# Loop branches announced ahead, and a new order of loads and set-up in the first phase of a graph and expert kernel

**Trace summary.** One profiled execution on the slowest core, in us unless ns is written; L12 is line 12 of the kernel. 1 busy time (PEld: TensorE's weight loads), 2 busy tenths in 40 slices (PEclk: granted clock), 3 DMA queues, 4 the chain that ended last, 5 costly groups with the idle time before them and its releaser, 6 DMA issues.

```text
span 3735.1 us, 61631 instructions
## 1 busy us (share of the span) xinstructions
PE 3512.6 (94%) x20023; PEld 2987.2 (80%) x20023; DVE 2560.8 (69%) x6516; ACT 2149.2 (58%) x3525; POOL 747.9 (20%) x793
## 2 busy tenths in 40 slices
PE   7877888749999999999999999999999999999999
PEld 5666766638888888888888888888888888888888
DVE  6546777647667667776776677767677767677675
ACT  2443444416666666666666666666666666666666
POOL 3435333131112111211121112111111211121110
PEclk9998999959999999999999999999999999999999
DMA  7545555321111111111111111111111111111110
GB/s 193 179 160 146 150 151 143 105 61 35 29 37 50 30 29 41 47 29 30 41 46 30 29 48 40 29 30 51 36 30 29 55 33 29 30 56 31 29 24 13
DMA packets 192309, 222.41 MB, mean 60 GB/s; under 512 B 58141, under 2 KB 166515, under 8 KB 191995
## 3 DMA queue, kind: packets, MB, share of 16 engines
q1 hardware_dynamic: 133194, 125.73, 11.9%
q0 software_dynamic: 28800, 85.56, 7.6%
q10 hardware_dynamic: 30000, 7.07, 0.9%
HBM read 154.97 MB, written 63.32 MB: 58 GB/s over the span
## 4 chain that ended last, share of the span: by engine, by line
PE 78%; issue 1%; DVE 1%; POOL 0%; DMA 0%; ACT 0%; ACTq 0%; DVEq 0%; POOLq 0%
PE e_u L1445 48%; PE e_y L1477 24%; PE e_misc L1395 2%; PE e_misc L1420 1%; PE e_misc L1414 1%; PE e_misc L1407 1%; PE e_misc L1434 1%; PE e_misc L1426 0%; POOL e_gat L1163 0%; PE e_misc L1386 0%; POOL e_gad L1163 0%; DMA e_gad<-h_table,e_targets 0%; PE e_misc L1380 0%; PE e_misc L1381 0%; DVE e_xin L1280 0%
## 5 line engine op out<-in xcount | busy, mean ns | idle before, releaser
L1209 ACT ACTIVATE e_h<-e_u,bn_shift,bn_scale 128x512 f32<-128x512 f32 (+1 forms) x1280 | 986.8, 771 | 1066.5 <-PE e_u L1445 1066.4
L1341 DVE TENSOR_TENSOR e_h_lo<-e_h,e_h_hi 128x512 fp32r<-128x512 f32 (+1 forms) x1280 | 920.2, 725 | 800.0 <-ACT e_h_hi L1209 751.8
L1209 ACT ACTIVATE e_h_hi<-e_u,bn_shift,bn_scale 128x512 fp32r<-128x512 f32 (+1 forms) x1280 | 976.0, 762 | 0.0
L1477 PE MATMUL e_y<-Wo_hi,e_h_hi 128*128 128x256 f32 x2512 | 709.4, 282 | 1.0 <-DVE e_acc L1358 1.0
L1477 PE MATMUL e_y<-Wo_lo,e_h_hi 128*128 128x256 f32 x2512 | 701.8, 279 | 0.0
L1477 PE MATMUL e_y<-Wo_hi,e_h_lo 128*128 128x256 f32 x2512 | 700.8, 279 | 0.0
L1358 DVE SCALAR_TENSOR_TENSOR e_acc<-e_y,e_share,e_acc 128x256 f32<-128x256 f32 x1256 | 526.8, 476 | 49.2 <-PE e_y L1477 48.6
L1445 PE MATMUL e_u<-e_z_hi,fW_hi 128*128 128x512 f32 (+1 forms) x1280 | 515.4, 403 | 20.6 <-issue 20.4
L1154 POOL TENSOR_TENSOR e_rstd<-e_vare,eps_half 128x4 f32<-128x4 f32 x40 | 57.1, 1428 | 2280.3 <-DVE e_vare L1296 2280.3
L1445 PE MATMUL e_u<-e_h_hi,fW_hi 128*128 128x512 f32 (+1 forms) x1280 | 513.5, 401 | 0.0
L1445 PE MATMUL e_u<-e_z_lo,fW_hi 128*128 128x512 f32 (+1 forms) x1280 | 503.2, 393 | 0.0
(11 more groups left out here) (199 smaller groups left out, 4281.0 us busy)
## 6 DMA issues: line engine op xcount, KB each, us to landing
h_table<-hrow POOLq DMA_DIRECT2D x40, 528.0 KB, 3.8
g_own<-h_table SPq DMA_DIRECT2D x20, 1056.0 KB, 10.3
h_table<-g_res SPq DMA_DIRECT2D x20, 1032.0 KB, 7.5
e_own<-h_table SPq DMA_DIRECT2D x40, 516.0 KB, 3.9
xin<-in_x SPq DMA_DIRECT2D x39, 512.0 KB, 3.7
e_xin<-in_x SPq DMA_DIRECT2D x39, 512.0 KB, 5.0
out<-e_acc SPq DMA_DIRECT2D x39, 512.0 KB, 3.2
stage_fW<-in_L_ffn_W ACTq DMA_DIRECT2D x16, 256.0 KB, 7.5
```

The costliest lines, as they stand in the source:

```text
L1209: ins = nc.scalar.activation(o[:, c, 0:w], up[l][:, c, 0:w], ACT.Relu, bias=shift[l][:, e, c:c + 1], scale=scale[l][:, e, c:c + 1])
L1341: nc.vector.tensor_tensor(h_lo[l][e % 2][:, c, 0:w], h[l][:, c, 0:w], h_hi[l][e % 2][:, c, 0:w].bitcast(F32), ALU.subtract).then_inc(lo_re ...
L1477: ins = nc.tensor.matmul(yp[:, j, :], hh[:, c, j * P:(j + 1) * P], ww[:, e, c, :], start=(n == 0), stop=(n == len(terms) - 1))
```

**Starting point.**

| | before |
|---|---|
| median of three runs | 3735.45 us |
| the profiled execution, its own time | 3737.77 us |
| its span | 3735.1 us |
| mean granted clock of TensorE | 0.981 |
| TensorE busy, all phases | 3512.6 us (94%) |
| first product with W1 begins | 50.72 us |
| last product with W1 ends | 274.65 us |
| first VectorE instruction of the second phase | 282.39 us |
| edge starts known to SyncE (first window transfer) | 27.66 us |
| batch-norm set-up on GpSimd, first to last instruction | 28.97 to 38.15 us |

**Reference program.**

```python
def gat_conv(x, src, dst, W, a_s, a_d, b, heads, ch):
    h = (x @ W).reshape(-1, heads, ch)
    al_s = jnp.einsum('nhc,hc->nh', h, a_s)
    al_d = jnp.einsum('nhc,hc->nh', h, a_d)
    e = jax.nn.leaky_relu(al_s[src] + al_d[dst], 0.2)
    m = jax.ops.segment_max(e, dst, num_segments=N)
    ex = jnp.exp(e - m[dst])
    denom = jax.ops.segment_sum(ex, dst, num_segments=N)
    alpha = ex / denom[dst]
    out = jax.ops.segment_sum(alpha[:, :, None] * h[src], dst, num_segments=N)
    return out.reshape(-1, heads * ch) + b

# every node also gets an edge to itself
h1 = relu(gat_conv(layernorm(x), src, dst, W1, as1, ad1, b1, 4, 64))
x  = x + gat_conv(h1, src, dst, W2, as2, ad2, b2, 1, 256)
y  = layernorm(x)
w  = softmax(y @ Wr + br)                       # 8 experts
h  = relu(bn(einsum('bfd,edh->bfeh', y, fW1) + fb1))
h  = relu(bn(einsum('bfeh,ehk->bfek', h, fW2) + fb2))
out = x + einsum('bfed,fe->bfd', einsum('bfeh,ehd->bfed', h, Wo) + bo, w)
```

**Modification.**

- x is loaded by ScalarE four groups ahead, from `evac_zT`, instead of by SyncE; the first four loads are issued by SyncE before anything else of weight. SyncE's loop has only the window transfers left.
- Expert weights are staged one expert at a time through one buffer, in the loop. The high and low parts of the second and third weight are both made in the last group of a turn.
- Only what W1 needs is set up before the loop, in pieces between the steps of the edge count. The set-up of W2, the router, the biases and the batch norms (now transposed by TensorE, then computed by GpSimd) comes after the loop.

```diff
-def ring(eng, count, front, back, slots=2):
+def ring(eng, count, front, back, slots=2, spare=0):
...
-    turns = (count - 1) // slots
+    turns = (count - 1) // slots - spare
     if turns > 1:
-        with eng.Fori(1, turns) as k:
+        with eng.bass.Fori(1, turns, engines=[eng.engine], hint_back_edge=True) as k:
...
-        stage = {n: sb(ctx, f"stage_{n}", [P, NE, KD, FH]) for n in wh}
+        stage = {n: sb(ctx, f"stage_{n}", [P, KD, FH]) for n in wh}
...
+        def load_x(eng, i, b):
+            if isinstance(i, int) and i == last:
+                eng.dma_start(xin[b][0:TAIL // SUPER], row_view(x, i, TAIL)).then_inc(x_loaded[b], 16)
+            else:
+                eng.dma_start(xin[b][:], row_view(x, i)).then_inc(x_loaded[b], 16)
...
         @block.sync
         def _(sp):
+            load_x(sp, 0, 0)
...
+            for i in range(1, 4):
+                load_x(sp, i, i)
...
-            def load(i, b, k):
-                wait_count(sp, z_ready, i - 3)
...
-            ring(sp, NSUPER, load, fill_windows, 4)
+            ring(sp, NSUPER, lambda i, b, k: None, fill_windows, 4)
...
         @block.gpsimd
...
             def back(i, b, k):
                 store_before(i, b, k)
-                if in_loop(k) and b > 0:
-                    low_part(k - 1, b - 1)
+                if in_loop(k) and b in (2, 3):
+                    for q in (0,) if b == 2 else (1, 2):
+                        low_part(k - 1, q)

             ring(pool, NSUPER, power, back, 4)
+            pool.wait_ge(bn_ready, 1)
...
         @block.scalar
...
+            def load_stage(e):
+                act.wait_ge(stage_used, e * len(names) + 1)
+                for name in names:
+                    act.dma_start(stage[name][:], v[name][bass.ds(e, 1)].rearrange("e (k p) n -> p (e k) n", p=P)).then_inc(stage_loaded, 16)
...
             def evac_zT(i, b, k):
                 act.wait_ge(zTp_ready, i + 1)
+                if not (isinstance(i, int) and i + 4 > last):
+                    load_x(act, i + 4, b)
                 wait_count(act, h_ready, (i - 1) * SUPER)
                 nc.scalar.activation(zT[b % 2][:], zTp[b % 2][:], ACT.Copy).then_inc(zT_ready, 1)
...
-                if in_loop(k) and b < len(names):
-                    high_part(k - 1, b)
+                if in_loop(k) and b == 0:
+                    load_stage(k - 1)
+                if in_loop(k) and b in (2, 3):
+                    for q in (0,) if b == 2 else (1, 2):
+                        high_part(k - 1, q)
...
+            ring(act, NSUPER, evac_zT, evac_h, 4, 1)
...
         @block.vector
...
+            for c in range(EARLY):
+                count_before(c)
+            dve.wait_ge(pe_set, 1)
+            nc.vector.tensor_copy(W1T[:].rearrange("p a b c -> p (a b c)"), set_p[:]).then_inc(att_ready, 1)
...
         @block.tensor
...
             ring(pe, NSUPER, transpose_z, project, 4)
+            pe.wait_ge(params_loaded, PARAMS)
+            pe.wait_ge(starts_ready, 1)
+            turn(W2x, KHID, D // P)
+            pe.wait_ge(bn_loaded, 160)
+            for l in range(2):
+                nc.tensor.transpose(cnt_p[:, l * 5 * NE * KH:(l + 1) * 5 * NE * KH], bn_rows[:, l, :], ident[0:5 * NE * KH, 0:5 * NE * KH])
+            pe.wait_ge(att_ready, 5)
...
             if turns > 1:
-                with eng.Fori(1, turns) as k:
+                with eng.bass.Fori(1, turns, engines=[eng.engine], hint_back_edge=True) as k:
...
             turns = (NSUPER - 4) // 2
-            with eng.Fori(1, turns) as k:
+            with eng.bass.Fori(1, turns, engines=[eng.engine], hint_back_edge=True) as k:
```

More of the change, by code:

```diff
@@ L212, in phase_edges_and_layer1 @@
         W2T = sb(ctx, "W2T", [P, KHID, D // P, P])
-        stage = {n: sb(ctx, f"stage_{n}", [P, NE, KD, FH]) for n in wh}
+        stage = {n: sb(ctx, f"stage_{n}", [P, KD, FH]) for n in wh}
         Wr_sb = sb(ctx, "Wr_sb", [P, KD, NE])
         bo_all = sb(ctx, "bo_all", [2 * QUAD + NE, D])
-        bn = {n: sb(ctx, f"bn_{n}", [P, NE, KH]) for n in
-              ("fb1", "g1", "be1", "m1", "v1", "fb2", "g2", "be2", "m2", "v2")}
+        bn_names = (("fb1", "g1", "be1", "m1", "v1"), ("fb2", "g2", "be2", "m2", "v2"))
+        bn_rows = sb(ctx, "bn_rows", [5 * NE * KH, 2, P])
+        bn_cols = sb(ctx, "bn_cols", [P, 2, 5 * NE * KH])
+        bn = {n: bn_cols[:, l, q * NE * KH:(q + 1) * NE * KH].rearrange("p (e c) -> p e c", c=KH)
+              for l in range(2) for q, n in enumerate(bn_names[l])}
         bnt = sb(ctx, "bnt", [P, NE, KH])
@@ L222, in phase_edges_and_layer1 @@
         set_p = ps(ctx, "set_p", [P, 512])
[L224 to L227, removed]
+        ends_loaded, W1_loaded, params_loaded, bn_loaded, bn_ready = (
+            S(n) for n in ("ends_loaded", "W1_loaded", "params_loaded", "bn_loaded", "bn_ready"))
+        stage_loaded, stage_used = S("stage_loaded"), S("stage_used")
+        const_ready, pairs_ready, list_stored = (S(n) for n in ("const_ready", "pairs_ready", "list_stored"))
         before_ready, before_used, counted, falls_ready, starts_ready = (
@@ L233, in phase_edges_and_layer1 @@
         h_stored = [S(f"h_stored{b}") for b in range(4)]
-        stats_seen, var_ready, rstd_ready, z_ready, zTp_ready, zT_ready, h_ready, hrow_ready = (
-            S(n) for n in ("stats_seen", "var_ready", "rstd_ready", "z_ready", "zTp_ready", "zT_ready", "h_ready", "hrow_ready"))
+        var_ready, rstd_ready, z_ready, zTp_ready, zT_ready, h_ready, hrow_ready = (
+            S(n) for n in ("var_ready", "rstd_ready", "z_ready", "zTp_ready", "zT_ready", "h_ready", "hrow_ready"))
         stage_split, dve_chain, pool_chain = S("stage_split"), S("dve_chain"), S("pool_chain")
         last = NSUPER - 1
+        EARLY = ECOLS // 4
         names = list(wh)
-        split_in_loop = min(NE, (NSUPER - 1) // 4 - 1)
+        split_in_loop = NE
         assert split_in_loop == (NSUPER - 1) // 4 - 1
@@ L244, in phase_edges_and_layer1 @@
         expert = lambda t, e: t[:, bass.ds(e, 1)].rearrange("p o k n -> p (o k n)")
-        PARAMS = 16 * (KD + KHID + 2 * HEADS + 2 * (D // P) + 7)
+        PARAMS = 16 * (KHID + 2 * (D // P) + 7)
+        def load_x(eng, i, b):
[3 more added lines that the diff above has]
+                eng.dma_start(xin[b][:], row_view(x, i)).then_inc(x_loaded[b], 16)
         block = ctx.enter_context(nc.Block())
@@ L250, in _ @@
         def _(sp):
+            few = ctx.enter_context(nc.allow_non_contiguous_dma(reason='vectors of parameters, once'))
+            load_x(sp, 0, 0)
             sp.wait_ge(const_ready, 1)
@@ L257, in _ @@
                          v["dst"][1 + body:E].rearrange("(p c) -> p c", p=1)).then_inc(ends_loaded, 16)
-            sp.dma_start(edge_list[E:E + TILE, :].rearrange("(o e) t -> o e t", o=1), pad[:]).then_inc(list_stored, 16)
-            def load(i, b, k):
-                wait_count(sp, z_ready, i - 3)
[L262 to L266, removed]
@@ L268, in fill_windows @@
-            def fill_windows(i, b, k):
[L269 to L273, removed]
+            sp.wait_ge(att_ready, 1)
+            for h in range(HEADS):
+                c, r = h * CH // P, h * CH % P
+                sp.dma_start(att[r:r + CH, c, HEADS + h:HEADS + h + 1],
+                             v["ad1"][h:h + 1, :].rearrange("o c -> c o")).then_inc(W1_loaded, 16)
@@ new lines, in _ @@
+            for i in range(1, 4):
+                load_x(sp, i, i)
+            sp.dma_start(edge_list[E:E + TILE, :].rearrange("(o e) t -> o e t", o=1), pad[:]).then_inc(list_stored, 16)
+            sp.wait_ge(pairs_ready, 1)
+            sp.dma_start(edge_list[0:E, :].rearrange("(p c) t -> p c t", c=ECOLS), pairs[:]).then_inc(list_stored, 16)
+            for k in range(KHID):
+                sp.dma_start(W2x[:, k, 0:D], v["W2"][k * P:(k + 1) * P, :]).then_inc(params_loaded, 16)
+            for s, a in enumerate((v["as2"], v["ad2"])):
+                for k in range(D // P):
+                    sp.dma_start(att2[:, k, s:s + 1], a[0:1, k * P:(k + 1) * P].rearrange("o c -> c o")).then_inc(params_loaded, 16)
@@ new lines, in _ @@
+            sp.dma_start(v["b1_col"][:], v["b1"].rearrange("(k c) -> c k", c=P)).then_inc(params_loaded, 16)
+            sp.dma_start(v["b2_row"][:], v["b2"].partition_broadcast(P)).then_inc(params_loaded, 16)
+            sp.dma_start(v["br_row"][:], v["br"].partition_broadcast(P)).then_inc(params_loaded, 16)
+            sp.wait_ge(att_ready, 2)
+            for n in range(3):
+                sp.dma_start(bo_all[n * QUAD:n * QUAD + NE, :], v["bo"]).then_inc(params_loaded, 16)
+            sp.dma_start(Wr_sb[:], v["Wr"].rearrange("(k p) e -> p k e", p=P)).then_inc(params_loaded, 16)
@@ L274, in fill_windows @@
+            for l in range(2):
+                for q, name in enumerate(bn_names[l]):
+                    sp.dma_start(bn_rows[q * NE * KH:(q + 1) * NE * KH, l, :],
```

(135 more changed lines are left out.)

**Outcome.** Run time went up by 2.0%.

The kernel after takes 3813.19 us (median of four runs, 3812.09 to 3814.25) against 3736.82 us for the kernel before on the same chip: ratio 1.0204, 95% interval 1.0186 to 1.0222. It is 76 us slower; 52 us faster had been forecast.

The account below looks back on a forecast made before the run. SyncE was taken to bound the first phase and TensorE the third. Gains of 30 us (first phase), 17 (third) and 5 (second) summed to 52 us, giving 3683 us, range 3665 to 3707.

Parts of the forecast that it names:

- SyncE bounds the first phase with x and window transfers by turns, 5.7 us a group, and taking x away frees it: First phase: SyncE issues x and four window transfers by turns, one group every 5.7 us, while VectorE waits for x.
- Its window transfers alone cost 4.8 us a group: First phase: without x, SyncE's windows cost about 4.8 us a group from 28 us on, ending near 222 us.
- TensorE's groups then take 5.0 us, 4.44 us of its own and 0.6 us for ScalarE's new work: First-phase loop: 4.44 us plus 0.3 for x issue and 0.3 for weight issues and paired splits; end near 237 us.
- The phase's tail grows by 8 us, from the batch-norm set-up now behind the loop: After the first-phase loop: exposed batch norms and W2 set-up widen the gap from 7.7 to about 16 us.
- First product near 37 us: First phase's start: VectorE enters the loop near 28 us, not 34; the first product begins near 37 us, not 50.72.
- Announced branches take 17 us off the third phase and 5 off the second: Closing branches: announcing them takes 17 of 20.4 us of TensorE's issue waits off the third phase, 5 us off the second.
- The other side: ScalarE becomes the bound at 6.5 us a group: First phase: ScalarE bounds with x and weight issues, announcements gain nothing, 3765 us; chance of slower 0.03.
- 30 had been forecast: Whole first phase: gain of 30 us, after a loop gain of 38 and a longer gap to the next phase.

**Why the prediction was wrong: a hand-over moved into one group.**

The main cause: in the kernel after GpSimd makes the low part of a weight in the same group in which ScalarE makes the high part; before, it did so one group later. ScalarE makes the high part behind the four copies of the group's products, and GpSimd's next `rstd` stands behind the low part, so z, and TensorE with it, waits for the group in hand to be finished. TensorE waited 16 times, 89.0 us, for z in the loop of the first phase. With ScalarE's high part alone moved one group earlier, and nothing else changed, that wait was 13.4 us and the kernel took 3715.65 us instead of 3813.19. With the hand-over alone moved into one group in the kernel before, it took 3867.02 us against 3738.15. Both directions show it.

Step by step:

- "SyncE bounds the first phase with x and window transfers by turns, 5.7 us a group, and taking x away frees it." Right for x: past 60 us VectorE waited 65.1 us for x before (which the rows of SyncE's issues that were cited do not show), and not at all after. But SyncE was freed of less than the sum said. "Its window transfers alone cost 4.8 us a group" was read from eight transfers in 9.61 us; these span only seven spaces from start to start, 1.32 us each, so 5.3 us a group. They took 1.34 us each in the kernel after (5.3 a group) and 1.43 with the high part one group earlier (5.7 a group).
- "TensorE's groups then take 5.0 us, 4.44 us of its own and 0.6 us for ScalarE's new work." This step failed. They took 8.07 us. The costs were added up for each engine by itself, as if the order of its stream still let it run ahead; the paired splits were counted as 0.3 us a group of delayed copies. The diff had them change places too (`b > 0`, `b - 1` became `b in (2, 3)` on both sides), and what ends a wait is the order in the streams, not the 1.25 us that a low part takes. No engine was near full in the loop after: of the 324 us from 40 to 364 us ScalarE was busy 110.9 us (its issues of transfers took 22 more), GpSimd 90.6, VectorE 120.8 and TensorE 223.0.
- TensorE's clock came on top. Behind idle stretches of 5 to 6 us its records show half the clock (eight transposes in 1.97 us where they take 1.04 at the full clock); over the loop the granted clock was 0.86 against 0.97 before, and 1.00 with the high part one group earlier. TensorE was busy 223.0 us for the loop against 194.0 before, so some 29 us of the loss are slower products, which the forecast did not foresee.
- "The phase's tail grows by 8 us, from the batch-norm set-up now behind the loop." Right in kind, too small: the gap from the last product to the second phase went from 7.7 to 19.8 us, 12.1 more. The batch-norm chain took 9.0 us, as forecast, but 2.8 us of W2's set-up and of handing over stand ahead of it, so its last instruction ends at 375.70 us, 11.8 us behind the last product. The second phase begins 7.9 us after that; before, GpSimd also idled 6.1 us there. What fills this time was not followed.
- "First product near 37 us." It came at 41.07, 9.65 us earlier than before instead of 13.7. VectorE's edge count waited 1.9 and 1.3 us for TensorE, which had itself waited for parameters until 8.65 us, and it reached the loop at 30.50 us, not 28; then an activation table load of 1.28 us, which the sum leaves out, stood before ScalarE's first copy.
- "Announced branches take 17 us off the third phase and 5 off the second." The mechanism was right: alone in the kernel before they took off 26.9 us. The third phase gave 25.1 us in the kernel after and 24.6 alone, more than the 20.4 us of TensorE's waits for issue; where the rest comes from was not followed. The second gave 0.9 us in the kernel after and 4.0 alone, and was 0.8 us longer with the high part one group earlier, so its 5 us are not shown. The Trainium skill, Runtime: NRT & Kernel Launch, Instruction fetch mechanics, says that fetching ahead is sequential and that a taken branch to a target outside the small window stalls for a fetch. The traces agree: the 16 waits of 1.3 us where a turn closes are gone once the branch is announced.
- "The other side: ScalarE becomes the bound at 6.5 us a group." The side was right, the mechanism was not. With ScalarE's whole new load kept and only the high part's place changed, groups took 5.55 us.

Even without the fault the rework of the first phase earned nothing here. With the high part one group earlier the kernel took 3715.65 us; with nothing but the announced branches put into the kernel before it took 3711.29 us (0.1% apart, too little to call the rework a loss). The start gained 9.65 us and the 40 groups 1.8 us (222.1 against 223.9), and the tail gave 12 back. The mis-read term of the window transfers also limits what 5.0 us a group could have brought. With the high part one group earlier, SyncE's issues were:

```profile
31.62 228.86 SPq L303 DMA_DIRECT2D windows<-edge_list  x160
```

They end at 260.5 us, not near 222, and the phase cannot end before they have landed. At that pace the second phase could have begun no sooner than about 268 us, an estimate from 260.5 and the 7.9 us that lay between the last work and the second phase in the kernel after; against 282.4 before, that is a gain of some 14 us where 30 had been forecast. Why the transfers came at 1.43 us here and at 1.34 in the kernel after was not tried. Nor was the exposed batch-norm set-up run apart.

**What to carry to other kernels.**

When work that one engine hands to another is moved within a software-pipelined loop (one in which an engine begins a group before the others have finished the last), write down for each group which instruction of the other engine it waits for and what stands behind it in its own stream. A hand-over between side jobs must take what was made a whole group earlier, or it ties the main pipeline's stages together, though every engine is far from full.

Take a rate from start to start, over whole turns of the loop: eight issues that fill 9.61 us hold seven spaces, not eight. Price what is moved behind a loop by its whole chain up to the next phase. Announcing the closing branches of long loop bodies was the one part of this change that paid, and it could be had alone.

**What the runs showed of the hardware.**

Announcing the branches also cut the instruction fetches on record. Part 3 of the page of the kernel before (queue, packets, MB, share) has first

```profile
q8 instruction: 180, 2.95, 0.3%
q14 instruction: 135, 1.10, 0.1%
```

and that of the kernel before with only the branches announced:

```profile
q8 instruction: 36, 0.59, 0.1%
q14 instruction: 35, 0.29, 0.0%
```

The loops turn as often and the bodies are as long, yet a fifth of the packets is recorded on q8. Whether the code is fetched less, or by a way that these queues don't show, the runs don't tell.

Small transfers of 128 rows of 8 bytes, each with its address read into a register first, held SyncE for 1.34 us each in the kernel after (213.93 us for 160), where the core's DMA moved 141 GB/s over the loop, and for 1.43 us in the one with the high part earlier, where it moved 204 GB/s. The issue itself is 0.34 us of that. Whether the other traffic makes the difference was not tested.
